# Reordered start and end of a routed-experts layer, and the part stores issued by ScalarE

## What was changed

At the start, the load of sample 3 and of the first routing weights are issued ahead of the second half of sample 0's parts, the routing of sample 1 is turned in block 4, not 5, and VectorE's steps for it come in another order. At the end, the projection of sample 14 comes two blocks earlier, and the last projection takes its terms in another order, its first one after the last experts. From sample 2 on, ScalarE issues the two stores of the high parts right after it has made them, and the two of the low parts one block later, after the second gelu. Sample 1's stay on SyncE.

```diff
@@ -35,6 +35,7 @@
 DRAINS = {"down": 1, "up": 1, "turn": 2, "heads0": 1, "heads1": 1, "logits": 1, "project0": 1, "project1": 1}
 SUMS = 2 * GROUPS
 FIRST_PAIR = ((None, None), ("up", 2), ("turn", 2), ("heads0", 2), ("heads1", 2), ("logits", 2), ("up", 3), (None, None))
+FIRST_STEPS = {1: (5, 9), 2: (9, 13), 3: (13, 19), 4: (19, 19)}
 STEPS = {5: (0, 3), 6: (3, 4), 7: (4, 5), 0: (5, 8), 1: (8, 10), 2: (10, 13), 3: (13, 15), 4: (15, 19)}
 FIRST = ((2, "down", 0), (2, "up", 0), (3, "down", 1), (2, "turn", 0), (3, "up", 1), (2, "heads0", 0), (3, "heads1", 0),
          (2, "logits", 0), (3, "turn", 1), (2, "heads0", 1), (3, "heads1", 1))
@@ -53,6 +54,8 @@
 
     if p == 0:
         return FIRST_PAIR[g]
+    if p == SAMPLES - 1 and g in (5, 7):
+        return ("project1", p - 1) if g == 5 else (None, None)
     name, s = (("turn", p + 2), ("heads0", p + 2), ("heads1", p + 2), ("logits", p + 2),
                ("project0", p - 1), ("down", p + 3), ("up", p + 3), ("project1", p - 1))[g]
     return (name, s) if real(s) and p < SAMPLES else (None, None)
@@ -64,6 +67,14 @@
         return [("logits", 1), ("down", 2)]
     name, s = stage(k // BLOCKS, k % BLOCKS)
     return ([(name, s)] if name else []) + ([("down", 3)] if k == 3 else [])
+
+
+def turned_in(k):
+
+    if k in (0, 4):
+        return k // 4
+    s = k // BLOCKS + 1
+    return s if k % BLOCKS == 5 and s > 1 and real(s) else None
 
 
 def ring_order():
@@ -97,8 +108,8 @@
             large(("out", k - 1))
         for key in small_stages(k):
             small(next(uses) % 4, key)
-        if k == 0 or (k % BLOCKS == 5 and real(k // BLOCKS + 1)):
-            key = ("route", 0 if k == 0 else k // BLOCKS + 1)
+        if turned_in(k) is not None:
+            key = ("route", turned_in(k))
             if small_stages(k):
                 where[key], before[key] = where[small_stages(k)[-1]], []
                 holder[where[key]].append(key)
@@ -229,6 +240,16 @@
         def expert_bank(k, h):
             return psum[:, 2 * where[("out", k)] + h]
 
+        def store_high(eng, s):
+            eng.wait_ge(hi_ready, s)
+            for c in range(CC):
+                eng.dma_start(parts_d[s, c, 0].rearrange("d a t -> a d t"), hi[s % 2][:, c].bitcast(F32)).then_inc(parts_stored[s % 2][c], 16)
+
+        def store_low(eng, s):
+            for c in range(CC):
+                eng.wait_ge(lo_ready, 2 * s + c + 1)
+                eng.dma_start(parts_d[s, c, 1].rearrange("d a t -> a d t"), lo[s % 2][:, c].bitcast(F32)).then_inc(parts_stored[s % 2][c], 16)
+
         block = ctx.enter_context(nc.Block())
 
         @block.sync
@@ -255,14 +276,6 @@
                 load_xT(s)
                 load_x(s)
                 load_profile(s)
-
-            def store_parts(s):
-                sp.wait_ge(hi_ready, s)
-                for c in range(CC):
-                    sp.dma_start(parts_d[s, c, 0].rearrange("d a t -> a d t"), hi[s % 2][:, c].bitcast(F32)).then_inc(parts_stored[s % 2][c], 16)
-                for c in range(CC):
-                    sp.wait_ge(lo_ready, 2 * s + c + 1)
-                    sp.dma_start(parts_d[s, c, 1].rearrange("d a t -> a d t"), lo[s % 2][:, c].bitcast(F32)).then_inc(parts_stored[s % 2][c], 16)
 
             def store_first_parts():
                 for c in range(CC):
@@ -322,18 +335,17 @@
             load_sample(2)
             store_first_parts()
             load_parts(0, 0)
-            load_parts(0, 1)
-            store_parts(1)
+            load_sample(3)
             store_route(0)
             load_first_wb()
-
+            load_parts(0, 1)
+            store_high(sp, 1)
+            store_low(sp, 1)
             load_wb(0, 1)
-            load_sample(3)
             load_parts(1, 0)
             store_route(1)
             load_wb(1, 0)
             load_sample(4)
-            store_parts(2)
             for p in range(1, SAMPLES):
                 if p >= 2:
                     store_out(p - 2)
@@ -341,8 +353,6 @@
                 load_wb(p, 1)
                 if real(p + 4):
                     load_sample(p + 4)
-                if real(p + 2):
-                    store_parts(p + 2)
                 if real(p + 1):
                     load_parts(p + 1, 0)
                     store_route(p + 1)
@@ -431,7 +441,7 @@
                         low_parts(s)
                     if g == 2 and 1 <= p < SAMPLES:
                         bias_residual(p - 1)
-                    if g == 7 and p == SAMPLES - 1:
+                    if g == 5 and p == SAMPLES - 1:
                         bias_residual(p)
                     if 0 <= k - 1 < LAST - 1:
                         sum_group(k - 1)
@@ -523,6 +533,10 @@
                             rectify(s)
                         if j == 1 and name == "logits":
                             high_parts(s)
+                            if s > 1:
+                                store_high(act, s)
+                        if j == 1 and g > 0 and stage(p, g - 1)[0] == "logits" and stage(p, g - 1)[1] > 1:
+                            store_low(act, stage(p, g - 1)[1])
 
         @block.vector
         def _(dve):
@@ -742,16 +756,18 @@
                         logit_differences(s)
                     if name in ("project0", "project1"):
                         finish(s, int(name[-1]))
-                    if g == 5 and real(p + 1):
+                    if g == 5 and p > 0 and real(p + 1):
                         keep_route(p + 1)
                     if k == 1:
-                        choose(1, *STEPS[0])
-                        normalise(2)
-                        choose(1, *STEPS[1])
                         weight(0, 0)
                         weight(0, 1)
-                    elif k > 1 and real(p + 1 + (g > 4)):
+                        normalise(2)
+                    if 0 < k < 5:
+                        choose(1, *FIRST_STEPS[g])
+                    elif k > 4 and real(p + 1 + (g > 4)):
                         choose(p + 1 + (g > 4), *STEPS[g])
+                    if k == 4:
+                        keep_route(1)
                     if g == 7 and real(p + 3):
                         normalise(p + 3)
             finish_last()
@@ -843,21 +859,26 @@
                                             start=(c == 0), stop=(c == CC - 1))
                 last.then_inc(small_filled[b], 1)
 
-            def project_last(rows, c, start=False, stop=False):
-                for t in range(T2):
-                    if stop:
-                        pe.wait_ge(last_paired, t + 1)
-                    last = nc.tensor.matmul(last_project[t], rows[:, t * P:(t + 1) * P], wo_s[:, c], start=start, stop=stop)
-                    if stop:
-                        last.then_inc(last_projected, 1)
+            def project_rows(rows, t, c, start=False, stop=False):
+                return nc.tensor.matmul(last_project[t], rows[:, t * P:(t + 1) * P], wo_s[:, c], start=start, stop=stop)
+
+            def project_last(rows, c, start=False):
+                for t in range(T2):
+                    project_rows(rows, t, c, start=start)
 
             def finish_projection():
+                take(("last", 0))
+                pe.wait_ge(summed, SUMS * (CC * SAMPLES - 1))
+                project_last(mixT[(SAMPLES - 1) % 2][:, 0], 0, start=True)
                 pe.wait_ge(weighted, 2 * LAST - 1)
                 for j in range(2):
                     project_last(wout[:, GROUPS - 1, j * TOK:(j + 1) * TOK], 1)
+                for t in range(T2):
+                    pe.wait_ge(last_paired, t + 1)
+                    project_rows(last_pair, t, 1)
                 pe.wait_ge(summed, SUMS * (CC * SAMPLES - 1) + SUMS - 2)
-                project_last(mixT[(SAMPLES - 1) % 2][:, 1], 1)
-                project_last(last_pair, 1, stop=True)
+                for t in range(T2):
+                    project_rows(mixT[(SAMPLES - 1) % 2][:, 1], t, 1, stop=True).then_inc(last_projected, 1)
 
             def hidden(n):
                 k, j = n // GE, n % GE
@@ -904,19 +925,13 @@
                 if k < LAST:
                     for j in range(GE):
                         hidden(GE * k + j)
-                else:
-                    take(("last", 0))
-                    pe.wait_ge(summed, SUMS * (CC * SAMPLES - 1))
-                    project_last(mixT[(SAMPLES - 1) % 2][:, 0], 0, start=True)
                 if k > 0:
                     experts(k - 1, 0)
                     experts(k - 1, 1)
                 for key in small_stages(k):
                     run(*key)
-                if k == 0:
-                    turn_route(0)
-                if k % BLOCKS == 5 and real(k // BLOCKS + 1):
-                    turn_route(k // BLOCKS + 1)
+                if turned_in(k) is not None:
+                    turn_route(turned_in(k))
             finish_projection()
```

## The program it belongs to

```python
z = relu(x @ Wd[id] + bd[id])
y = x + z @ Wu[id] + bu[id]
n = (y - mean(y)) * rsqrt(var(y) + 1e-5) * g[id] + b[id]
h = n @ Wm + bm                      # 8 heads of 32 channels
t = h.reshape(tokens * 8, 32)
w = softmax(t @ expert_emb)          # 16 experts
topw, topi = top_k(w, 2)
eo = gelu(t @ W1[e] + b1[e]) @ W2[e] + b2[e]
comb = (eo[topi] * topw).sum()
out = x + comb.reshape(tokens, 256) @ Wo + bo
```

## Where the time went without the edit

| what | value |
|---|---|
| median of 3 runs | 669.88 us |
| the profiled execution | 668.97 us |
| its span in the profile | 667.2 us |
| TensorE busy, 160 to 560 us | 80.00 us of every 80 us |
| ScalarE busy, 160 to 560 us | 71.09 to 71.77 us of every 80 us |
| TensorE busy, 40 to 50 / 50 to 60 / 60 to 80 us | 3.33 / 9.80 / 15.35 us |
| DMA share, 30 to 40 / 40 to 50 / 50 to 60 us | 0.42 / 0.90 / 1.00 |

### Its profile

The page is one execution under the profiler, slowest core; times in us unless marked ns, Lnnn a source line. Parts: engine busy times, 40 slices in busy tenths (PEclk is TensorE's granted clock), DMA queues, the critical chain, the costliest instruction groups (busy, mean ns, idle before and its releaser), DMA issues.

```text
span 667.2 us, 14928 instructions
## 1 busy us (share of the span) xinstructions
PE 634.7 (95%) x5740; PEld 403.8 (61%) x5740; DVE 536.9 (80%) x1070; ACT 555.3 (83%) x570; POOL 401.1 (60%) x388
## 2 busy tenths in 40 slices
PE   4667999989999999999999999999999999999998
PEld 2444656656666666666666666666666666665655
DVE  1875688878988989898898989888898988978444
ACT  1463898969898989989898988888988888999994
POOL 2314466646666757666675666667666666666564
PEclk9888999989999999999999999999999999999999
DMA  7669199796949779595968869595886859395940
GB/s 202 194 167 209 40 223 177 180 223 166 224 132 230 189 162 218 144 213 153 221 173 190 216 140 218 142 224 153 204 212 141 182 131 220 92 221 120 210 92 33
DMA packets 39737, 116.48 MB, mean 175 GB/s; under 512 B 5746, under 2 KB 26610, under 8 KB 35442
## 3 DMA queue, kind: packets, MB, share of 16 engines
q1 hardware_dynamic: 39666, 115.52, 73.1%
HBM read 100.82 MB, written 14.68 MB: 173 GB/s over the span
## 4 chain that ended last, share of the span: by engine, by line
PE 84%; DMA 7%; SPq 3%; issue 2%; ACT 2%; DVE 1%; POOL 1%; DVEq 0%; POOLq 0%; ACTq 0%
PE psum L874 34%; PE psum L883 32%; PE psum L842 4%; PE psum L810 4%; PE psum L779 3%; PE psum L824 2%; PE psum L788 2%; DMA xT<-in_xt 2%; DMA wb<-route_scratch 2%; ACT hid L495 1%; DMA route_scratch<-routeT 1%; SPq L265 1%; PE psum L801 1%; SPq L301 1%; DMA parts<-parts_scratch 1%
## 5 line engine op out<-in xcount | busy, mean ns | idle before, releaser
L495 ACT ACTIVATE hid<-psum,b_s 128x1024 f32<-128x1024 f32 x512 | 530.9, 1121 | 70.4 <-PE psum L874 70.4
L403 POOL TENSOR_TENSOR total<-total,wout 128x512 f32<-128x512 f32 x190 | 247.8, 1304 | 152.8 <-DVE wout L684 138.5
L874 PE MATMUL psum<-parts,w_s 128*128 128x512 f32 x1024 | 289.8, 423 | 11.4 <-DVE wout L684 8.9
L684 DVE SCALAR_TENSOR_TENSOR wout<-psum,b_s,wb 128x256 f32<-128x256 f32 x512 | 220.8, 478 | 86.5 <-PE psum L883 82.8
L883 PE MATMUL psum<-hid,w_s 128*32 128x256 f32 x4096 | 249.1, 383 | 0.0
L874 PEld LDWEIGHTS psum<-parts,w_s 128*128 128x128 f32 x1024 | 186.4, 191 | 68.6 <-ACT hid L495 18.0
L883 PEld LDWEIGHTS psum<-hid,w_s 128*32 128x32 f32 x4096 | 120.4, 110 | 114.7 <-ACT hid L495 45.2
L398 POOL TENSOR_TENSOR total<-wout 128x512 f32<-128x512 f32 x32 | 41.3, 1290 | 50.0 <-DVE wout L684 49.8
L810 PE MATMUL psum<-ynT,wm_s 128*128 128x256 f32 x128 | 37.4, 420 | 1.6 <-DVE ldiff L580 1.6
L385 POOL TENSOR_TENSOR lo<-hT,hi 128x256 fp32r<-128x256 f32 x32 | 23.6, 759 | 23.9 <-ACT hi L462 23.4
L842 PE MATMUL psum<-wo_s,mixT 128*128 128x256 f32 x120 | 33.9, 405 | 0.0
(11 more groups left out here) (61 smaller groups left out, 418.4 us busy)
## 6 DMA issues: line engine op xcount, KB each, us to landing
wb<-route_scratch SPq DMA_DIRECT2D x124, 512.0 KB, 8.9
parts<-parts_scratch SPq DMA_DIRECT2D x64, 256.0 KB, 6.3
xT<-in_xt SPq DMA_DIRECT2D x16, 256.0 KB, 12.9
pf<-in_prof SPq DMA_DIRECT2D x16, 256.0 KB, 12.0
xin<-in_x SPq DMA_DIRECT2D x16, 256.0 KB, 13.1
parts_scratch<-hi SPq DMA_DIRECT2D x32, 128.0 KB
parts_scratch<-lo SPq DMA_DIRECT2D x32, 128.0 KB
out_rows<-fin SPq DMA_DIRECT2D x15, 256.0 KB, 5.9
```

The source lines that it names most:

```text
L403: nc.gpsimd.tensor_tensor(total[:], total[:], wout[:, g, h * HALF:(h + 1) * HALF], ALU.add).then_inc(summed, 1)
L495: nc.scalar.activation(hid[k % 2][:, j], hidden_banks(n), ACT.Gelu, bias=b1_s[:, e:e + 1]).then_inc(gelu_done, 1)
L684: last = nc.vector.scalar_tensor_tensor(out=wout[:, g, at:at + TOK], in0=expert_bank(k, h)[:, j * TOK:(j + 1) * TOK], scalar=b2_s[:, e:e + 1],
L874: last = nc.tensor.matmul(hidden_banks(n)[:, cols], w1_s[:, e], parts[c][:, cols], start=True, stop=True)
```

## Timing with the edit

The kernel now needs 1.3% more time.

The kernel after takes 678.98 us, the median of 4 runs (676.47 to 680.08), against 670.17 us (668.26 to 670.75) of the kernel before in the same series. The ratio is 1.0131, with a 95% interval of 1.0095 to 1.0167. So it is slower by about 9 us. The profiled execution took 678.31 us, with a span of 676.5 us; before, the span was 667.2 us, so the two traces differ by 9.3 us. The mean granted TensorE clock is 0.982 in both.

The account below looks back on a forecast made before the run. The prediction took TensorE as the bound from 160 to 560 us, with ScalarE close behind. From 669.9 us it took 5 (start) and 1.5 (end) and added 14 (stores on ScalarE): 677 us, range 661 to 689 us.

Parts of the forecast that it names:

- TensorE is the bound, and ScalarE is close behind it: From 160 to 560 us waits run through TensorE's matmuls alone; after the high parts a later gelu is a later matmul.
- An issue on ScalarE costs as much as on SyncE: Steady stretch: stores take SyncE's 1.21 us (high) and 1.10 us (low); TensorE loses about 1.1 us a sample, 14 to 15 us.
- The low stores cost nothing: Steady stretch: the low stores wait for nothing recent and pass under a gelu and the slack of their block.
- the case that they do hold the gelus up: Steady stretch: if the low stores delay the gelus as well, the kernel takes about 687 us; no chance of its own.
- The start gives 5 us: Before sample 3's down matmul: its load, issued some 15 us earlier, removes TensorE's 4.85 us wait, a gain of 5 us.
- Nothing is gained on SyncE, since no load is late: Steady stretch: taking the stores off SyncE gains nothing, as no load is late there.
- The end gives 1.5 us: At the end: two projections (1.1 and 1.03 us) leave the way of the last experts, against 0.7 us more earlier: 1.5 us.
- the 0.7 us that were forecast: Near the end: the cost in an earlier block, set against the two projections no longer ahead of the last experts.
- The sum: Whole kernel: 669.9 - 5 - 1.5 + 14 = 677 us; chance 0.55 for slower by over 0.5%.
- the other side: Issues cost ScalarE little or its engine works on, so only the ends count: 663 us; faster by over 0.5% had 0.33.

## Afterwards

### Why the prediction held: its steps one by one

**The main cause.** The kernel after is slower because the two stores of the high parts are issued by ScalarE right behind the activation that makes them. They have to wait for it, so no gelu is under way while ScalarE issues them, and its engine stands idle for 1.16 or 1.17 us in 13 of the 14 passes and for 1.72 us in the first. At this place the next hidden matmul needs the buffer that the late gelu still holds, so TensorE waits too. A pass grew from 38.47 to 39.74 us, 17.8 us in all. With those two stores alone put back on SyncE the kernel took 660.25 us, and with all four still on ScalarE but the two issued one gelu later it took 663.69 us, against 678.98 us.

**TensorE is the bound, and ScalarE is close behind it.** This was right. The 2.10 us hidden matmuls after the high parts, against 1.87 us in most blocks, had marked a place where a late gelu is a late matmul. It need not be the only one: in the kernel before, the eight hidden matmuls behind the short turning stage take 2.05 us (403.43 us, and the like a pass earlier and later). No store stands there, and no run tried one.

**An issue on ScalarE costs as much as on SyncE.** The prediction assumed this from SyncE's 1.21 us for the two high stores, but then counted 1.0 to 1.1 us a pass, 14 us in all; its own 1.21 us would have made 16.9 us and a sum of 680 us. The trace shows 1.08 us for the two issues on ScalarE, so the assumption was good, but the term was too small: 1.27 us a pass, 17.8 us. The extra is the time that an activation otherwise saves by starting before its forerunner has drained (0.52 us from `hi` to the next gelu, though `hi` takes 0.63 us) and the gaps around the issues. With an issue that waits for `hi` between them, this overlap is lost.

The Trainium skill, in "DMA: Bandwidth & Descriptors", section "Issuing engines are not separate DMA queues", says that starting DMAs from several engines saves only the sequencer's time to start them. This case agrees: with all stores on SyncE the kernel was as fast as with the low ones on ScalarE, 660.58 against 660.25 us.

**The low stores cost nothing.** This was right, though it had been assumed without a row for it. With them alone on ScalarE the kernel took 660.25 us, and with them alone put back on SyncE, 680.29 us. They wait for something long done, and so are mostly issued while gelus run. In the kernel after ScalarE stood idle for them in two passes only, for 0.42 us near 72 us and 0.46 us near 104 us, and no wait of TensorE followed. The prediction's figure for the case that they do hold the gelus up, 687 us, was too low by its own terms: 1.10 us in each of 14 passes on top of 677 us is 692 us, outside its range.

The Trainium skill, in "TensorE: Matmul & The Clock Gate", section "Architectural detail: the array is 16× 32×32, not 1× 128×128", puts a strict first-in first-out queue of 8 entries ahead of ScalarE. The traces agree that a queue is there: with only the low stores on ScalarE, an issue began at 371.72 us, before the gelu ahead of it in the program had started (371.99 us). No run here shows how deep the queue is.

**The start gives 5 us.** This was too small: it gave 7.9 us by TensorE's waits, and 8.3 us by the place of the same matmul in the kernel with all stores on SyncE. The prediction saw only the 4.85 us wait for sample 3's load, which did vanish. It overlooked that the diff also puts VectorE's first weighting ahead of the normalising and of most routing steps. The weighting then started at 44.57 us in place of 48.10, and TensorE's wait for it fell from 6.67 to 3.03 us, and a new wait of 1.17 us at the second weighting took a part of that back. That this is VectorE's order and not the order of the loads is read from the two traces, in which the weights' DMAs were issued within 0.1 us of each other; no run took it alone.

**Nothing is gained on SyncE, since no load is late.** From 160 us on this was right. But at 138 us the kernel before had a wait of 2.23 us for late routing weights, whose way began behind four stores that held SyncE's queue for 11 us. It is gone in the kernel after, and also with all stores put back on SyncE, so by these traces, one of each kernel, it went with the reordered start. Which of its steps did it, and how much of it is chance, stays open.

**The end gives 1.5 us.** This was too large: it gave 0.4 us. Two projections of 2.1 us in all did go from ahead of the last experts, but these then waited for the last gelu, so the way from the end of the last gelu to the end of the span shortened by only 1.1 us, from 9.5 us (657.67 to 667.2) to 8.4 us (668.09 to 676.5). Put two blocks earlier, the projection held up the blocks there, by about as much as the 0.7 us that were forecast: from the projection ahead of it to the last gelu it took 14.5 us in place of 13.7.

**The sum.** The forecast was 677 us, with 14 us lost in the passes and 6.5 us won at the ends. Measured were 678.98 us, with 17.8 us lost and 8.3 us won. The two errors, 3.8 and 1.8 us, partly cancel, and so it is in part luck that the time came out within 2 us. Within the 8.3 us, too, two errors cancel in part: the start was forecast too low and the end too high. With the stores left on SyncE the ends alone bring 660.58 us, which is the time the prediction named for the other side (663 us) to within 2.4 us.

### What to carry to other kernels

In this case a DMA issued from a computing engine cost nothing that could be measured when that engine had work in hand while its sequencer issued, and its full issue time and a little more when it waited for the instruction just ahead of it. One independent instruction between the producer and the issue brought back 15.3 of 18.4 us; it is worth trying elsewhere. Before moving an issue to an engine, look for the place in the chain where that engine's lateness becomes the bound engine's wait; here it was the block in which the high parts are made. And when a change has two parts, time them apart: here the reordered ends were worth 1.1% and the place of the high stores cost 2.8%.

### What the runs showed of the hardware

The stores of the parts by line and engine, in the kernel after (first in the line the engine; then duration in ns as min/median/max, first and last start us):

```profile
L246 ACTq DMA_DIRECT2D parts_scratch<-hi x28: 521/528/1092, 65.6 to 579.2; - x28
L251 ACTq DMA_DIRECT2D parts_scratch<-lo x28: 512/526/1251, 71.5 to 583.3; - x28
```

And in the kernel before:

```profile
L262 SPq DMA_DIRECT2D parts_scratch<-hi x30: 537/568/3245, 30.6 to 570.8; - x30
L265 SPq DMA_DIRECT2D parts_scratch<-lo x30: 507/534/4002, 31.8 to 572.0; - x30
```

An issue of the same store takes about the same on either engine, 0.53 us on ScalarE and 0.53 to 0.57 us on SyncE (medians). But the longest took 4.0 us on SyncE, near 111 us, where its stores followed on many queued loads and the DMA engines' share from 100 to 110 us was 1.03; the longest on ScalarE took 1.25 us, and 1.80 us with the high stores one gelu later. No run here tells whether the queue or the moment made that difference. In the kernel before, the routing's store and its weights stood behind these long issues, and TensorE waited 2.23 us for them.
